# The last two blocks of a two-layer decoder moved into the block of programs that computes the others, with new job orders

**Trace summary.** How to read it: one execution, slowest core, us unless ns; L and a number is a source line. 1 busy time by engine, 2 the same in 40 slices (tenths; PEclk the granted TensorE clock), 3 DMA queues, 4 the chain that set the end, 5 groups by cost and what they waited for, 6 DMA issues and landing times. The chain is left out here.

```text
span 1142.5 us, 24314 instructions
## 1 busy us (share of the span) xinstructions
PE 1045.7 (92%) x8458; PEld 797.5 (70%) x8458; DVE 778.7 (68%) x1748; ACT 633.5 (55%) x1160; POOL 599.9 (53%) x932
## 2 busy tenths in 40 slices
PE   5689999999989999999999999999999995999975
PEld 4446777777767777777776777777777664878853
DVE  4467788787776556666768787878878532577771
ACT  2235666666655766666545566666666672555420
POOL 3243444546445455555568987878778300134333
PEclk9879999999999999999999999999999997999985
DMA  6976686574764445455444665655647721035546
GB/s 195 119 94 86 100 106 106 76 93 64 101 80 58 86 76 95 92 93 93 83 57 57 78 82 67 92 75 80 83 70 101 93 22 41 14 116 163 158 127 201
DMA packets 123626, 104.94 MB, mean 92 GB/s; under 512 B 26841, under 2 KB 123241, under 8 KB 123497
## 3 DMA queue, kind: packets, MB, share of 16 engines
q1 hardware_dynamic: 118882, 100.76, 54.0%
q10 hardware_dynamic: 4624, 2.63, 1.2%
HBM read 29.47 MB, written 4.19 MB: 29 GB/s over the span
## 5 line engine op out<-in xcount | busy, mean ns | idle before, releaser
L643 ACT ACTIVATE l_probs<-l_sT 128x1024 f32<-128x1024 f32 (+1 forms) x320 | 322.8, 1024 | 131.7 <-PE l_sT L984 73.5
L841 DVE TENSOR_REDUCE l_nmax<-l_ring 128x2 f32<-128x512 f32 (+1 forms) x384 | 249.4, 675 | 106.3 <-PE l_ring L1015 100.3
L984 PE MATMUL l_sT<-qstack,kstack 99*128 99x256 bf16 (+2 forms) x1280 | 186.4, 272 | 2.8 <-ACT l_probs L643 2.8
L1015 PE MATMUL l_ring<-kstack,qstack 96*128 96x256 bf16 (+1 forms) x1024 | 141.6, 250 | 20.0 <-issue 7.7
L1000 PE MATMUL l_o<-l_probs,v_heads 128*32 128x256 f32 (+1 forms) x2560 | 158.0, 383 | 0.0
L984 PEld LDWEIGHTS l_sT<-qstack,kstack 99*128 99x128 bf16 (+2 forms) x1280 | 125.4, 104 | 30.5 <-ACT l_probs L643 4.7
L1065 PE MATMUL l_ring<-wT,l_zT 128*128 128x256 f32 x512 | 126.2, 385 | 3.7 <-DVE l_tokk L862 2.6
L1015 PEld LDWEIGHTS l_ring<-kstack,qstack 96*128 96x128 bf16 x1024 | 74.4, 99 | 79.0 <-issue 26.9
L505 POOL TENSOR_SCALAR factors<-mv 128x2 f32<-128x2 f32 (+1 forms) x77 | 17.7, 229 | 184.0 <-DVE mv L898 157.6
L1000 PEld LDWEIGHTS l_o<-l_probs,v_heads 128*32 128x32 f32 (+1 forms) x2560 | 73.2, 109 | 56.9 <-issue 16.7
L1065 PEld LDWEIGHTS l_ring<-wT,l_zT 128*128 128x128 f32 x512 | 91.0, 190 | 23.3 <-issue 13.6
(11 more groups left out here) (195 smaller groups left out, 1870.8 us busy)
## 6 DMA issues: line engine op xcount, KB each, us to landing
qstack<-l_qpart SPq DMA_DIRECT2D x288, 128.0 KB, 4.2
kstack<-l_kpart SPq DMA_DIRECT2D x192, 128.0 KB, 4.9
t_experts<-in_experts SPq DMA_DIRECT2D x60, 256.0 KB, 3.0
kstack<-l_kpart SPq DMA_DIRECT2D x96, 60.0 KB, 3.5
out_y<-x_res SPq DMA_DIRECT2D x16, 256.0 KB, 3.8
x_res<-in_x SPq DMA_DIRECT2D x1, 2048.0 KB, 15.8
l_cx<-in_ctx SPq DMA_DIRECT2D x16, 90.0 KB, 3.0
t_cx<-in_ctx SPq DMA_DIRECT2D x16, 90.0 KB, 3.0
```

What stands on the lines that cost most here:

```text
L643: act.activation(probs[g % 4][0:kp, :], sT[g % 2][0:kp, :], ACT.Sigmoid if sig(u) else ACT.Exp, scale=HD ** -0.5).then_inc(p_ok, 1)
L841: dve.tensor_reduce(nmax[u % 2][:, tt, h0:h0 + hb], bank("s", u, i)[:, 0:hb * sk].rearrange("p (h k) -> p h k", h=hb), AX_X, ALU.max, nega ...
L984: i = pe.matmul(sT[g % 2][0:kp, j * S:(j + 1) * S], kstack[u % SLOTS][0:rows_used, col * width(u) + kt * kp:col * width(u) + (kt + 1) * kp ...
L1015: m = pe.matmul(out[:, j * sk:(j + 1) * sk], qstack[u % SLOTS][0:STACK, (h0 + j) * S + tt * P:(h0 + j) * S + (tt + 1) * P], kstack[u % SLO ...
```

**Timings so far.**

- time, median of 3 runs: 1142.99 us (1142.23 to 1144.87)
- the profiled execution: 1144.24 us, span 1142.5 us
- busy, share of the span: PE 92%, PEld 70%, DVE 68%, ACT 55%, POOL 53%
- mean granted TensorE clock: 0.969 of full speed
- tail's first instruction: 954.45 us from the span's start

**Task.**

```python
# x: (16, 256, 256) f32; ctx: (16, 120, 192) f32; every x + f(layernorm(x))
x = x + attn0(ln(x))                    # 16 heads of 16, softmax
x = x + cross0(ln(x), ctx)              # 16 heads of 16, softmax
x = x + linear0(ln(x))                  # x @ (int4-rounded w + a @ b) + bias
x = x + attn1(ln(x))                    # rms norm, rotary q and k, 16 heads, sigmoid renormalised
# the "tail" of the kernel is the last two:
q = ln(x) @ Wq + bq; k = ctx @ Wk + bk; v = ctx @ Wv + bv       # one head of 256
x = x + softmax(q @ k.T / 16) @ v
xr = ln(x).reshape(B, 2, 128, D)                                # chunks of 128 tokens
proj = xr.mean(axis=2) @ hyperplanes                            # 6 numbers a chunk
e1 = sum(2**i * (proj[i] > 0)); e2 = e1 ^ 2**argmin(|proj|)
x = x + 0.5 * (xr @ expert_weights[e1] + xr @ expert_weights[e2])   # 64 experts of 256x256 f32
```

**Change tried.** The tail becomes a set of functions, one for each engine, called from the layers' own loops wherever a job's name begins with "t."; there is no barrier and no second block. Its tiles and banks are those that the layers no longer need (each first use waits for that), its weights are loaded in period 20 of the layers, and its first jobs are written between the last units' in the list DRAIN. Pairs of experts get 12 buffers for 8. For the last two groups (chunks 24 to 31, four sequences) SyncE issues the first expert of each chunk and ScalarE the second, GpSimd adds nothing, and TensorE accumulates both products, eight matmuls a sequence for four. The orders of the layers' periods, of the start, of the tail and of the end are written anew.

```diff
 ORDERS = {
     "self": """
-        sT0 p0q qa s s qb np dq0 s sT1 s pv2 e0 pv3 o1 e1 s s ka s kb p0k dk0 p1q oT1 sT2 e2 dq1 p2q dq2 sT3 e3 nT p1k
-        dk1 s p2k dk2 lo l1 l2 va q0 rows vb s pv0 pv1 o0 s aT s s sT4 e4 s z cl e5 oT0 ws qm q1 s sT5 qA sT6 e6 fac xs
-        xb s w pa st cx xf pb sT7 e7 s lw lf qB""",
+        sT0 p0q qa dq0 s sT1 s qb np s s pv2 e0 pv3 o1 e1 s s ka s kb p0k dk0 p1q oT1 sT2 e2 dq1 p2q dq2 sT3 e3 nT p1k
+        dk1 s p2k dk2 lo l1 l2 va q0 rows vb s pv0 pv1 o0 s aT s s sT4 e4 s z cl e5 oT0 ws qm q1 sT5 s qA sT6 e6 fac xs
+        xb s w pa cx e7 st xf pb s lw lf sT7 qB""",
     "cross": """
-        np sT0 qa p0q qb s sT1 pv2 p0k e0 pv3 o1 s e1 s ka kb dq0 s dk0 oT1 p1q nT dq1 dk1 sT2 va fr vb p1k p2q rope_q
-        s rope_k aT e2 sT3 dq2 s rows s p2k fxb fz dk2 pv0 pv1 cx o0 e3 xb cl pa z fst fac ffac pb qT st fa fb oT0 kT s""",
+        p0q np t.w sT0 qa qb s sT1 pv2 p0k e0 pv3 o1 s e1 s ka kb dq0 s oT1 dq1 dk1 sT2 p1q nT va fr dk0 vb p1k p2q
+        rope_q s rope_k aT e2 sT3 dq2 s rows s p2k fxb fz dk2 pv0 pv1 cx o0 e3 xb cl pa fac pb ffac qT st fa fb oT0 z
+        fst s kT""",
     "sigmoid": """
-        qa sT0 qb rope_q sT1 p0q dq0 pv2 e0 o1 e1 pv3 ka kb rope_k sT2 p1q oT1 e2 dq1 p0k dk0 va fr dq2 e3 vb rows dk1
-        p2q sT3 pv0 pv1 o0 aT p2k dk2 fxb sT4 st p1k fz e4 sT5 pa z pb e5 xb sT6 fac ffac fst qT e6 fa fb sT7 oT0 e7 kT""",
+        qa sT0 qb rope_q sT1 p0q dq0 pv2 e0 pv3 ka kb rope_k o1 e1 sT2 p1q oT1 e2 dq1 p0k dk0 va fr dq2 e3 vb rows dk1
+        p2q sT3 pv0 pv1 o0 aT p2k dk2 sT4 fxb sT5 st p1k fz e4 pa z pb e5 xb fac ffac fst sT6 qT e6 fa fb oT0 sT7 e7 kT""",
 }
 
 
 SPLIT = "p0q:{0} dq0:{0} ka:{0} kb:{0} p0k:{0} dk0:{0} {1} p1q:{0} dq1:{0} p1k:{0} dk1:{0} p2q:{0} dq2:{0} p2k:{0} dk2:{0}"
 FILL = (
     "xf:0 wi xs:0 rows:0 z:0 bi xs:1 xf:1 qa:0 qb:0 bv p0q:0 dq0:0 ka:0 kb:0 p0k:0 dk0:0 dk1:0 rows:1 z:1 p1q:0 "
...
-    "dq1:0 p1k:0 p2q:0 dq2:0 p2k:0 dk2:0 qa:1 qb:1 dq0:1 p0q:1 ka:1 kb:1 p0k:1 dk0:1 rows:2 z:2 xs:2 p1q:1 dq1:1 "
-    "p1k:1 dk1:1 p2q:1 dq2:1 p2k:1 dk2:1 l0 va:0 vb:0 s:0 s:0 qa:2 s:0 qb:2 p0q:2 dq0:2 ka:2 kb:2 p0k:2 dk0:2 s:0 "
...
+    "dq1:0 p1k:0 dk2:0 qa:1 qb:1 p2q:0 dq2:0 p2k:0 dq0:1 p0q:1 ka:1 kb:1 p0k:1 dk0:1 rows:2 z:2 xs:2 p1q:1 dq1:1 "
+    "p1k:1 dk1:1 dk2:1 l0 va:0 vb:0 s:0 p2q:1 dq2:1 p2k:1 s:0 qa:2 qb:2 s:0 p0q:2 dq0:2 ka:2 s:0 kb:2 p0k:2 dk0:2 "
...
+        "qB": (15,), "t.w": (20,)}
...
-PERIODS = range(-1, LAST + 1)
-ORDER = {p: jobs_of(p) for p in PERIODS}
-TAIL_ORDER = "cl fac s q rows2 hash choose z y pT k z2 v rows cx mean add out"
+TAIL_ORDER = "cl fac s q hash choose z y rows2 v pT rows k out mean add z2 cx"
+TAIL_LEAD = {"s": 0, "pT": 0, "out": 0, "q": 1, "k": 1, "v": 1, "z": 2, "rows": 3, "cx": 2, "cl": 3, "fac": -1, "add": -5, "y": -6}
...
+DRAIN_FROM = 46
+TAIL_FROM, TAIL_TO = 1, 15
+DRAIN = (
+    "pv:45:2 sT:46 sT:46:1 e:46 pv:45:3 va:47 e:46:1 o:45:1 sT:46:2 oT:45:1 e:46:2 sT:46:3 e:46:3 pv:46 pv:46:1 "
+    "o:46 aT:45 st:44 vb:47 sT:46:4 e:46:4 sT:46:5 pa:45 sT:46:6 pb:45 e:46:5 fac:44 e:46:6 sT:46:7 oT:46 e:46:7 "
+    "t.bits:0 sT:47 pv:46:2 e:47 pv:46:3 o:46:1 sT:47:1 e:47:1 sT:47:2 oT:46:1 e:47:2 sT:47:3 e:47:3 pv:47 pv:47:1 "
+    "o:47 aT:46 sT:47:4 st:45 e:47:4 sT:47:5 pa:46 pb:46 e:47:5 sT:47:6 fac:45 e:47:6 sT:47:7 e:47:7 t.cl:0 "
+    "t.rows:0 t.cl:1 oT:47 o:47:1 pv:47:2 pv:47:3 t.z:0 oT:47:1 t.cx:0 aT:47 t.rows:1 st:46 fac:46 t.k:0 pa:47 "
+    "pb:47 t.cl:2 st:47 fac:47 t.q:0 t.v:0 t.rows:2 t.cx:1 t.z:1 t.cl:3 t.s:0 t.k:1 t.q:1 t.z:2 t.pT:0 t.rows:3 "
+    "t.cx:2 t.v:1 t.out:0")
+
+
+END = (
+    "t.fac:14 t.s:15 t.rows2:13 t.y:9 t.pT:15 t.mean:6 t.add:10 t.z2:13 t.out:15 t.fac:15 t.rows2:14 t.hash:6 "
+    "t.z2:14 t.z2:15 t.rows2:15 t.choose:6 t.add:11 t.fetch:6 t.y:10 t.mean:7 t.hash:7 t.choose:7 t.y:11 t.fetch:7 "
+    "t.y:12 t.y:13 t.y:14 t.y:15")
+
+
+def explicit_jobs(words):
+    out = []
...
+ORDER = {p: jobs_of(p) for p in range(-1, DRAIN_FROM)}
+ORDER[DRAIN_FROM] = explicit_jobs(DRAIN)
+ORDER.update({DRAIN_FROM + 1 + n: [("t." + job, b, 0) for job, b in tail_jobs(p)] for n, p in enumerate(range(TAIL_FROM, TAIL_TO))})
+ORDER[max(ORDER) + 1] = explicit_jobs(END)
+PERIODS = range(-1, max(ORDER) + 1)
...
+        tail = tail_programs(nc, t, d, lambda name: stage_sems.new("t_" + name), {
+            "st": st, "z": z, "zT": zT, "cx": cx, "cxT": cxT, "qT": whole, "parts": parts["q"][0] + parts["q"][1], "small": tok_sin,
+            "banks": [b[:, h * 512:(h + 1) * 512] for b in sT for h in range(2)] + [copy_bank, o_bank[:, :, :].rearrange("p g s -> p (g s)")]
+            + ring_bank,
+
+            "weights_free": [(ring_full, ring["vb", B - 1, 0] + 1), (copy_full, copied["kb", B - 1, 0] + 1),
+                             (ring_empty, ring["vb", B - 1, 0] + 1)],
+            "z_free": [(copy_full, max(copied[job] for job in z_jobs) + 1)],
+            "cx_free": [(copy_full, copied["cx", 2 * B - 1, 0] + 1)],
+            "rows_of": lambda b: [(factors_ok, factor_counts["sigmoid", b])],
+            "whole_free": {w: [(third_ok[w][True], B)] for w in "qk"},
+            "parts_free": [(stack_dma["q"][i], COPY_DMAS * (UNITS // 2)) for i in range(2)],
+            "small_free": [(rot_ok[w], B) for w in "qk"],
+            "scores_free": [(p_ok, len(chunk))], "copy_free": [(copy_empty, len(copied))], "o_free": [(o_ok, 2 * UNITS)],
+            "ring_free": [(ring_empty, len(ring))]})
         block = ctx.enter_context(nc.Block())
 
         w_src = [d["in_proj"][0:D], d["in_proj"][D:2 * D], d["in_proj"][2 * D:3 * D], d["out_proj"],
...
+            tail_job = tail["tensor"](pe)
             for p in PERIODS:
                 for job, u, i in ORDER[p]:
+                    if job[0:2] == "t.":
+                        tail_job(job[2:], u)
...
-def tail_stage(nc, t, d):
+def tail_programs(nc, t, d, sem, m):
...
-    ROWS, EXPERTS = 5, 2 * PER
+    ROWS, EXPERTS = 5, 3 * PER
+    DIRECT = (B // GROUP - 2) * PER
...
+    w = {name: t["wT"][:, j, :, :] for j, name in enumerate(("c_wq", "c_wk", "c_wv"))}
+    bc_v = t["bc_in_v"]
+    st, z, z2, cx = m["st"], m["z"][0], m["z"][1], m["cx"]
+    zT, cxT = m["zT"], m["cxT"]
+    qT = [m["qT"][w_][:, :].rearrange("p (k s) -> p k s", k=KT) for w_ in "qk"]
+    part = [buf[:, :].bitcast(F32) for buf in m["parts"]]
+    kT = [part[i][:, 0:KT * SC].rearrange("p (k s) -> p k s", k=KT) for i in range(2)]
+    v = [part[2 + i][0:SC, 0:D] for i in range(2)]
+    probs = part[4][:, 0:TT * SC].rearrange("p (t s) -> p t s", t=TT)
+    pT = part[5][0:SC, 0:S]
+    z2T = [t["wT"][:, 3 + i, :, :] for i in range(ROWS)]
+    experts = [half.rearrange("p (j k f) -> p j k f", j=2, k=KT) for buf in t["qstack"][0:2] + t["kstack"] for half in halves(buf)]
+    both = [half[:, i * KT * D:(i + 1) * KT * D].rearrange("p (k f) -> p k f", k=KT) for half in halves(t["qstack"][2]) for i in range(2)]
+    small = m["small"]
+    taken = [0]
...
+        def load_experts(g):
+            sp.wait_ge(picked_ok, g + 1)
+            row = picked_row[0:1, g * 2 * PER:(g + 1) * 2 * PER]
+            sp.dma_start(row, picked[:, :]).then_inc(picked_dma, 16)
+            sp.wait_ge(picked_dma, 16 * (g + 1))
+            for c in range(g * PER, (g + 1) * PER):
+                if c >= EXPERTS:
+                    sp.wait_ge(both_ok, c - EXPERTS + 1)
+                load_expert(sp, c, 0)
+                if c < DIRECT:
...
-                    elif job == "choose" and b == B // GROUP - 1:
-                        act.wait_ge(picked_dma, 16 * (b + 1))
-                        for c in range(b * PER, (b + 1) * PER):
-                            act.wait_ge(both_ok, c - EXPERTS + 1)
-                            load_expert(act, c, 1)
+            elif job == "fetch":
+                act.wait_ge(picked_dma, 16 * (b + 1))
+                for c in range(b * PER, (b + 1) * PER):
+                    act.wait_ge(both_ok, c - EXPERTS + 1)
+                    load_expert(act, c, 1)
...
+        def experts_times(b):
...
+                if c < DIRECT:
+                    mats = [both[c % PER]]
+                else:
+                    pe.wait_ge(expert_dma[c % EXPERTS], 32 * (c // EXPERTS + 1))
+                    mats = [experts[c % EXPERTS][:, e] for e in range(2)]
+                for n, (mat, k) in enumerate((mat, k) for mat in mats for k in range(KT)):
+                    i = pe.matmul(y_bank[b % 2][:, tt * D:(tt + 1) * D], z2T[b % ROWS][:, k, tt * P:(tt + 1) * P], mat[:, k, :],
+                                  start=(n == 0), stop=(n == KT * len(mats) - 1))
+            i.then_inc(y_ps, 1)
...
-        tail_stage(nc, t, d)
```

More of the change, by code:

```diff
@@ L730, in _ @@
                 w_loads(act, j, first_raw[j], w_dma[j])
+            tail_job = tail["scalar"](act)
             for p in PERIODS:
@@ L904, in _ @@
             link(dve.memset(zeros, 0.0))
+            tail_job = tail["vector"](dve)
             for p in PERIODS:
@@ new lines, in tail_programs @@
+    nmax, rden = take(TT), take(TT)
```

(272 more changed lines are left out.)

588 lines of the change are left out of this document (177 added, 411 removed), and 8 rows, old and new, of tables (FILL, FIRST_PERIOD).

**Estimate beforehand.** The prediction saw TensorE busy nine tenths and more of nearly every slice, with loose time at the start, the barrier and the last two slices. Savings of 13 + 8 + 3 = 24 us off 1143 gave 1119 us, range 1108 to 1131.

**Effect.** New time over old: 0.9751, so faster.

The kernel takes 1114.95 us (median of 4, 1110.49 to 1116.71) against 1142.61 us: 27.7 us less, a ratio of 0.9751 with a 95% interval of 0.9717 to 0.9784. The profiled execution has a span of 1114.8 us against 1142.5.

A forecast was written before the change was run, and what follows sets the result against it.

The forecast's parts named there:

- The term of 13 us: At the barrier: nearly all of 12.3 us idle and slow TensorE time back, plus a little of the drain before; minus 13 us.
- The term of 8 us at the end: At the end: two queues and 12 buffers remove 9.1 us, last GpSimd sum 1.26 us goes, matmuls cost; net minus 8 us.
- the two groups' competing transfers: At the end: transfers of two groups now compete, counted against the saving without a size of their own.
- The 16 additional matmuls: At the end: 16 more matmuls cost about 6 us, at 4.58 us for 12, half expected hidden under the transfers.
- The orders' 3 us: Start and layers: new orders touch small waits only, the start's slices lacking mostly for data and dependencies; minus 3 us.
- The feared loss: Layers: rewritten self, cross, sigmoid periods hold TensorE up 0.6 us in each of 48, 29 us, ending 1148; slower's chance 0.05.

**Why the prediction was right, and which terms were off.**

**The whole.** Forecast were 1119 us in a range from 1108 to 1131, as the sum of three savings: 13 us at the barrier, 8 us at the end, 3 us by new orders at the start and in the layers. Measured were 1114.95 us, 27.7 us less than before where 24 were forecast. The two traces give 17.5, 5.7 and 4.9 us for the three places, and 0.3 us are lost between. The direction and the places were right; none of the three had its size, and that the sum came within 4 us is in part luck: two terms were too small and one too large.

**Main cause: the first jobs of the tail cover the chain of the last layer unit.** That chain is its projection, residual and statistics, each of which waits for the one before. Before, the tail began when the unit was finished. TensorE was idle 9.9 us of 15, and the little work it had ran at clock 0.50. With the kernel after changed only so that all layer jobs precede all tail jobs, with no barrier and early weights, the time is 1128.4 us, 13.5 us up, and the stretch from a late layer residual to the tail's first scores is 13.3 us longer (2.0 us of it because the clock fell earlier in that trace than in the kernel before). That is about half of the 27.7 us. Loading weights and contexts late as well costs 2.9 us more in that stretch, or 4.9 us if it is measured from the last residual. What then remains of the 17.5 us for the barrier and the opening of a second block is 1.2 us.

**The term of 13 us was too small.** It took 12.3 us of idle and slow time from one window, 950 to 965 us, and 0.7 us for the last periods before. Measured are 15.0 us between the last residual and the first scores, which came only at 968.3 us, behind the window, and 2.4 us in the periods before, where tail work now stands between the last units' steps; with all layer jobs first these 2.4 us are lost again. The mechanism, tail work as fill for the last unit, was right. Calling the place the barrier was not, for the barrier is the smallest part of it.

**The term of 8 us at the end was too large.** It does not follow from its own parts: 9.1 us of wait and 1.26 us of the last GpSimd sum, less 3 us for half of the added matmuls, are 7.4 us, and the two groups' competing transfers were to come off that without a price. The 9.1 us are the time that the last group's picks waited while SyncE issued eight loads (8.8 us). Indeed the wait fell to 1.6 us. But the row of picks then travels among the loads of the group before: from its issue to the first load it is 6.3 us, 4.1 us before. So 7.6 us were won and 2.2 us given back; behind the first load only 0.3 us changed, so the GpSimd sum gave next to nothing. The DMA slices of the kernel after, 0.35 us each from 1086 to 1100 us, show it:

```profile
DMA  0000000075999897787877877999997410000017
GB/s 0 0 0 0 0 0 0 0 184 158 369 375 383 237 269 255 266 252 243 255 228 249 243 258 246 304 331 378 386 363 266 161 59 23 3 0 0 0 29 222
```

The row was issued at 1092.25 us; the DMA engines work on until about 1098 us, and the next loads start at 1098.5 us. The row of the group before, issued at 1085.25 us with nothing in flight, had its loads under way at 1087.8 us, 2.5 us later. The Trainium skill, "DMA: Bandwidth & Descriptors", section "Queues, rings and completion order", states that a transfer's semaphore increment lands only after every earlier write of that DMA engine, across its queues. The traces agree: the more is in flight when the row starts, the longer its trip, 2.5 us with nothing left, 4.1 us in the kernel before and 6.3 us here.

How much of this the second queue makes is shown only in part. With SyncE alone issuing the last two groups the kernel took 1119.3 us, and picks to end take 28.5 us in the trace, against 24.1 with two queues and 29.8 before. But 1.9 us of these 4.4 come from the last group's own loads, of which ScalarE issued half already in the kernel before. Up to the first load the second queue is worth 2.5 us. Another 2.9 us up to there were won with one queue as well, since the last picks now come 5.3 us behind the group before them and not 3.4 us; that points to the new order of the end, which no run tried by itself. The same page, section "Issuing engines are not separate DMA queues", says that issuing from several engines saves only the time it takes to initiate the transfers, usually small relative to the DMA itself. Here that time is 8.4 to 9.0 us for eight loads of 256 KB at addresses read from picks, and it stood on the path; two queues issue them in 4.1 and 4.5 us.

**The 16 additional matmuls cost nothing that can be seen, though they were priced wrongly.** They were put at 6 us, from a row in which 12 take 4.58 us, of which half was to show. But that row counts instructions, and an f32 matmul has two here: the 16 are the 32 instructions that TensorE runs more, 12 us at that price. The row also stands where TensorE waits and its clock is low. In the kernel after, eight instructions back to back take 1.97 to 1.99 us, so 32 are 8 us, and they fill time in which TensorE was idle or slow. With GpSimd adding those experts as before, the kernel took 1116.9 us, and the clock at the end falls from 1.00 to 0.59 and 0.57. So the sum in TensorE keeps the clock up. That it saves time is not shown: without it picks to end take 25.0 us, against 24.1 us in the kernel after, but 24.9 us in the same kernel with 8 buffers for 12, where TensorE adds too. The more buffers are worth nothing that can be seen (1115.7 us with 8).

**The orders' 3 us were too few.** Put into the kernel before by themselves, the new orders of the start and of the layers take off 6.4 us (ratio 0.9937, 0.9915 to 0.9958). In the traces of the kernels before and after it is 4.9 us, 3.1 us by the first residual and 1.8 us more by unit 41 of 48, but in six other traces with the same orders 5.6 to 6.5 us: the trace of the kernel after is at the low end. The forecast looked at the start's slices and called their holes dependencies; the orders did fill some: from 60 to 80 us TensorE is busy 17.6 us, not 16.8, and its clock is 0.86, not 0.78, with the orders alone and in the kernel after alike.

**The feared loss stayed small.** The strongest case against was 0.6 us lost in each of 48 periods. The cross periods did lose: their residuals are ahead of the kernel before by 4.2 us at the fourth cross unit, 3.0 us at the fifth and 2.5 us at the last. The sigmoid units win it back, to 4.9 us at unit 41. The loss at the fifth is not the orders': the same kernel with 8 buffers, which differs only far behind that point, is 4.3 us ahead at the fourth and at the fifth. Of the rest, 1.4 us go from the thirteenth cross unit to the last, and all six other traces with these orders, the one with the orders alone among them, lose 1.4 to 1.6 us there. So that loss is the orders'; which of their changes makes it was not tried. The tail's own new order brought nothing that can be seen: 15 sequences take 125.8 us, 125.3 before, and 125.1 to 126.9 in three more kernels with it.

**What to carry to other kernels.**

Where two stages of a kernel meet, read the cost from the last work that runs at full pace in one to the first that does in the other, not from the barrier: the barrier with the second block was 1.2 us here, the bare chain at half clock 13 us. Early loads alone do not close such a gap; work of the next stage has to stand between the steps of the last chain. Where a small transfer decides what is loaded next, both the queue it waits in and the transfers it travels behind count, and shortening the first can lengthen the second. And a run that undoes a part should put back just what was there: the one with a single queue took away a division that the kernel before had.

**What the runs showed that was not expected.**

Removing the barrier and loading early, without interleaving, left TensorE at clock 0.50 to 0.58 for 15 us (940 to 955 us), and eight matmul instructions took 3.75 us for 1.89. A short loss of work thus costs twice: as idle time, and as slow work behind it. And more matmul instructions can be as fast as fewer: 22 in 4.54 us busy at clock 1.00, with both experts multiplied, against 12 in 4.81 us at 0.59, with their sum.
